# Early zero products as four short ones in place of one f32 product, and fourteen more of them

## What was changed

The six early `keep` stages (up to about 25 us) that had counts divisible by 4 are written as counts below 4, so that each f32 zero product becomes four bf16 ones of 256 columns. In the stretch ahead of `router_fold`, 16 units become 22. A new stage `pad` puts bf16 zero products of one column, four before `centre` and four after. The later `keep` stages stay as they were. Only TensorE's sequence is touched.

```diff
-    fold_qk ctx_T.0 keep.1.4 ctx_T.1 x_T.0 x_T.1 keep.3.4 queries.0 queries.1 scores.0 fold_vo scores.1 values.0 fold_bias tern_total probs_T.0
-    keep.1.4 attended.0 probs_T.1 values.1 keep.0.4 keep.0.12 router_fold keep.0.4 ctx_T.2 ctx_T.3 attended.1 x_T.2 x_T.3 queries.2 queries.3 centre
-    x1_T.0 x1_T.1 scores.2 scores.3 logits.0 logits.1 b2_order probs_T.2 values.2 probs_T.3 choice_T.0 values.3 choice_T.1 attended.2 attended.3
+    fold_qk ctx_T.0 keep.1.3 keep.1.1 ctx_T.1 x_T.0 x_T.1 keep.3.3 keep.3.1 queries.0 queries.1 scores.0 fold_vo scores.1 values.0 fold_bias
+    tern_total probs_T.0 keep.1.3 keep.1.1 attended.0 probs_T.1 values.1 keep.0.3 keep.0.1 keep.0.3 keep.0.3 keep.0.3 keep.0.3 keep.0.3 keep.0.3
+    router_fold keep.0.3 keep.0.1 ctx_T.2 ctx_T.3 attended.1 x_T.2 x_T.3 queries.2 queries.3 pad.0.4 centre pad.0.4 x1_T.0 x1_T.1 scores.2 scores.3
+    logits.0 logits.1 b2_order probs_T.2 values.2 probs_T.3 choice_T.0 values.3 choice_T.1 attended.2 attended.3 gather.0 gather.1 keep.2.1 x1_T.2
...
+    def pad(unit):
+
+        bank, count = unit
+        for _ in range(count):
+            pe.matmul((A + Bk)[bank][:, 0:1], w.idle[:, 0:P], w.idle[:, 0:1], start=True, stop=True)
```

More of the change, by code:

```diff
@@ L72 @@
 PE_ORDER = """
-    fold_qk ctx_T.0 keep.1.4 ctx_T.1 x_T.0 x_T.1 keep.3.4 queries.0 queries.1 scores.0 fold_vo scores.1 values.0 fold_bias tern_total probs_T.0
-    keep.1.4 attended.0 probs_T.1 values.1 keep.0.4 keep.0.12 router_fold keep.0.4 ctx_T.2 ctx_T.3 attended.1 x_T.2 x_T.3 queries.2 queries.3 centre
-    x1_T.0 x1_T.1 scores.2 scores.3 logits.0 logits.1 b2_order probs_T.2 values.2 probs_T.3 choice_T.0 values.3 choice_T.1 attended.2 attended.3
-    gather.0 gather.1 keep.2.1 x1_T.2 hidden.0.0 logits.2 x1_T.3 logits.3 choice_T.2 hidden.0.1 keep.1.3 choice_T.3 gather.2 hidden_T.0.0 gather.3
@@ new lines @@
+    tern_total probs_T.0 keep.1.3 keep.1.1 attended.0 probs_T.1 values.1 keep.0.3 keep.0.1 keep.0.3 keep.0.3 keep.0.3 keep.0.3 keep.0.3 keep.0.3
+    router_fold keep.0.3 keep.0.1 ctx_T.2 ctx_T.3 attended.1 x_T.2 x_T.3 queries.2 queries.3 pad.0.4 centre pad.0.4 x1_T.0 x1_T.1 scores.2 scores.3
+    logits.0 logits.1 b2_order probs_T.2 values.2 probs_T.3 choice_T.0 values.3 choice_T.1 attended.2 attended.3 gather.0 gather.1 keep.2.1 x1_T.2
+    hidden.0.0 logits.2 x1_T.3 logits.3 choice_T.2 hidden.0.1 keep.1.3 choice_T.3 gather.2 hidden_T.0.0 gather.3 hidden_T.0.1 results.0.0 hidden.1.0
@@ new lines @@
+    results.0.1 results.0.2 results.0.3 keep.3.4 hidden.1.1 hidden_T.1.0 c_T.0 c_T.1 hidden_T.1.1 results.1.0 results.1.1 scatter.0 results.1.2 c_kv.0
+    results.1.3 scatter.1 c_kT.0 c_T.2 c_T.3 c_kv.1 rounded_T.0 q_project.0 c_kv.2 scatter.2 scatter.3 rounded_T.1 c_kT.1 q_T.0 keep.7.2 q_project.1
+    c_kv.3 c_kT.2 scores0.0 keep.1.7 q_T.1 scores1.0 rounded_T.2 rounded_T.3 c_kT.3 scores0.1 q_project.2 keep.2.4 q_project.3 max_T.0 keep.0.3
+    scores1.1 keep.0.1 weights0.0 q_T.2 q_T.3 scores0.2 max_T.1 weights1.0 weights0.1 scores1.2 scores0.3 weighted.0 keep.4.1 weights1.1 max_T.2
@@ L85 @@
+    scores1.3 weights0.2 heads_T.0 weighted.1 max_T.3 weights1.2 heads_T.1 weights0.3 keep.0.2 weighted.2 keep.0.1 weights1.3 heads_T.2 keep.0.8
+    weighted.3 keep.0.5 heads_T.3 keep.0.9 o_rounded_T.0 o_rounded_T.1 keep.2.2 o_rounded_T.2 o_project.0 o_project.1 o_project.2 x3_T.0 x3_T.1
+    keep.0.8 o_rounded_T.3 joint.0 x3_T.2 o_project.3 joint.1 joint.2 x3_T.3 base.0 joint.3 base.1 base.3 base.2 down_T.0 down_T.1 up.0 down_T.2
+    down_T.3 up.1 up.2 up.3
 """
@@ L727, in up @@
         pe.matmul(A[t][:, 0:D], w.dnT[t][0:NR], w.wu[:], start=False, stop=True, skip_group_check=True).then_inc(s.up, 1)
-    stages = dict(keep=keep, fold_qk=fold_qk, fold_vo=fold_vo, fold_bias=fold_bias, tern_total=tern_total, router_fold=router_fold, centre=centre, b2_order=b2_order,
+    stages = dict(keep=keep, pad=pad, fold_qk=fold_qk, fold_vo=fold_vo, fold_bias=fold_bias, tern_total=tern_total, router_fold=router_fold, centre=centre, b2_order=b2_order,
                   ctx_T=ctx_T, x_T=x_T, queries=queries, values=values, scores=scores, probs_T=probs_T, attended=attended, x1_T=x1_T,
```

## The program it belongs to

```python
# x, ctx: (32, 128, 256) f32; four layers, each added to x
x = x + L0_xattn(ctx, ctx, layernorm(x))        # one head of 256, softmax over 128 keys
x = x + L0_ffn(layernorm(x))                    # for each group of 32 tokens each expert takes its argmax token
x = x + L1_xattn(layernorm(x), ctx)             # 16 query heads, 8 kv heads, ternary weights, 8-bit activations
x = x + L1_ffn(layernorm(x))                    # dense W, plus one of four low-rank branches by top-1 of a router
```

## Baseline

| | |
|---|---|
| median of 3 runs | 114.97 us (114.67 to 115.24) |
| the profiled execution | 114.61 us |
| span of the slowest core in it | 112.8 us (cores: 112.1 to 112.8) |
| mean granted TensorE clock of the cores | 0.990 to 1.000 |
| TensorE (PE) busy | 102.3 us, 91%, 1095 instructions |
| its weight loads (PEld) | 71.7 us, 64%, 1095 instructions |
| VectorE (DVE), ScalarE (ACT), GpSimd (POOL) busy | 79.2, 62.3, 48.7 us |
| zero products in the profile | 24 bf16 at the start, 36 records of f32, the other bf16 ones |

### One profiled run, no edit

How to read it: one execution, slowest core, us unless ns; L and a number is a source line. 1 busy time by engine, 2 the same in 40 slices (tenths; PEclk the granted TensorE clock), 3 DMA queues, 4 the chain that set the end, 5 groups by cost and what they waited for, 6 DMA issues and landing times.

```text
span 112.8 us, 3007 instructions; the slowest of 8 cores (112.1 to 112.8 us)
## 1 busy us (share of the span) xinstructions
PE 102.3 (91%) x1095; PEld 71.7 (64%) x1095; DVE 79.2 (70%) x252; ACT 62.3 (55%) x171; POOL 48.7 (43%) x131
## 2 busy tenths in 40 slices
PE   6989989979999889999999989798889998899980
PEld 4676977857895566685864546466656565469650
DVE  2042199688789549824497878999679769788761
ACT  4005142208873921742232799999989976764720
POOL 6813065943560397620000987831012328446500
PEclk9999999999999999999999999999999999999996
DMA  2899999999999980003553630000000000000014
GB/s 55 259 245 294 344 388 329 334 349 321 265 312 360 419 302 26 0 6 99 144 141 93 189 91 0 9 0 0 6 0 0 6 0 0 0 0 0 9 47 140
DMA packets 6780, 15.73 MB, mean 139 GB/s; under 512 B 927, under 2 KB 5102, under 8 KB 5742
## 3 DMA queue, kind: packets, MB, share of 16 engines
q1 hardware_dynamic: 6622, 15.53, 43.4%
q10 hardware_dynamic: 144, 0.00, 0.1%
HBM read 12.91 MB, written 0.52 MB: 119 GB/s over the span
## 4 chain that ended last, share of the span: by engine, by line
PE 51%; DVE 23%; ACT 7%; POOL 5%; issue 5%; DMA 5%; POOLq 1%; DVEq 0%
DMA wqk<-in_wqk 5%; DVE mx L1342 4%; PE bank_B L491 4%; PE bank_B L560 4%; PE bank_A L581 3%; PE bank_A L560 3%; PE bank_B L581 3%; PE bank_A L500 3%; PE bank_A L386 2%; PE bank_A L402 2%; PE bank_B L645 2%; PE bank_B L416 2%; DVE ob L1368 2%; ACT chosen L803 2%; PE bank_A L612 2%
## 5 line engine op out<-in xcount | busy, mean ns | idle before, releaser
L402 PE MATMUL bank_A<-idle 128*128 128x256 f32 x36 | 10.2, 391 | 0.0
L776 ACT ACTIVATE arena<-bank_A 128x256 f32<-128x256 f32 x4 | 1.4, 384 | 11.0 <-PE bank_A L386 11.0
L386 PE MATMUL bank_A<-ident,arena 128*128 128x128 f32 x32 | 6.1, 288 | 1.1 <-ACT arena L748 0.5
L402 PEld LDWEIGHTS bank_A<-idle 128*128 128x128 f32 x36 | 6.0, 191 | 1.3 <-issue 0.8
L946 POOL TENSOR_SCALAR x_rms<-f_mv 128x1 f32<-128x1 f32 x4 | 1.0, 239 | 13.5 <-DVE f_mv L1116 13.2
L386 PEld LDWEIGHTS bank_A<-ident,arena 128*128 128x128 f32 x32 | 3.4, 140 | 4.2 <-ACT arena L748 1.9
L1342 DVE TENSOR_REDUCE mx<-bank_A 128x4 f32<-128x512 f32 x8 | 5.5, 685 | 0.8 <-PE bank_A L645 0.8
L1342 DVE TENSOR_REDUCE mx<-bank_B 128x4 f32<-128x512 f32 x8 | 5.4, 683 | 0.9 <-PE bank_B L645 0.9
L396 PE MATMUL bank_B<-idle 128*128 128x256 bf16 x24 | 4.7, 385 | 1.0 <-DVE idle L1101 1.0
L874 ACT ACTIVATE arena<-bank_B,factor 128x512 f32<-128x512 f32 x8 | 5.3, 688 | 0.3 <-PE bank_B L673 0.2
L874 ACT ACTIVATE arena<-bank_A,factor 128x512 f32<-128x512 f32 x8 | 5.4, 689 | 0.1
(11 more groups left out here) (263 smaller groups left out, 334.6 us busy)
## 6 DMA issues: line engine op xcount, KB each, us to landing
w<-in_w SPq DMA_DIRECT2D x8, 1024.0 KB, 19.8
chosen<-wvo_in SPq DMA_DIRECT2D x8, 128.0 KB, 2.5
chosen<-staged SPq DMA_DIRECT2D x8, 128.0 KB, 2.4
tern_in<-in_tern SPq DMA_DIRECT2D x1, 768.0 KB, 8.0
b<-in_b SPq DMA_DIRECT2D x5, 128.0 KB, 16.8
wqk<-in_wqk SPq DMA_DIRECT2D x1, 512.0 KB, 5.3
x<-in_x SPq DMA_DIRECT2D x4, 128.0 KB, 5.1
ctx<-in_ctx SPq DMA_DIRECT2D x4, 128.0 KB, 6.5
```

The lines of the kernel that those rows point to most:

```text
L386: mm = pe.transpose(bank[:, c * P:(c + 1) * P], t[:, c * P:(c + 1) * P], w.ident[:])
L402: pe.matmul(bank[:, 0:D], zeros, zeros.unsqueeze(1).to_broadcast([P, DC, P]), start=True, stop=True)
```

## Expected

TensorE itself was taken to mostly bound the kernel where the change acts; 0.1 + 0.45 = 0.55 us later at the logits, perhaps a third lost in gaps, gave +0.35 us: 115.3 us, between 114.6 and 116.0.

## Measured

New time over old: 1.0043, so close to no change.

The changed kernel takes 115.59 us (median) against 114.97 us; the ratio is 1.0043, with a 95% interval of 1.0026 to 1.006, so about 0.5 us slower. Run again later, it gave 1.0052 (1.0026 to 1.0077). A few disturbed executions are left out of these comparisons.

What follows compares the result with a forecast made beforehand.

Steps and rivals of the forecast that it cites:

- Replacing an f32 zero product by four bf16 ones moves no time: In the zero products before router_fold: four f32 products take 0.43 us each, four bf16 ones also 0.43 us.
- Six more products in the wait overrun it by about 0.1 us: Before router_fold: six new bf16 products take 0.66 us, filling TensorE's 0.56 us idle and overrunning by about 0.1 us.
- The eight short ones cost 0.25 to 0.8 us, likeliest 0.45: Around centre, which followed queries without a gap: one-column bf16 products at 0.03 to 0.10 us each, likeliest 0.45 us together.
- So 0.55 us later at the logits: At the logits: overrun of 0.1 us plus 0.45 us for the short products makes 0.55 us later.
- the discount: After the logits: most of the delay reaches the end, perhaps a third is lost in gaps, leaving +0.35 us.
- The clock has nothing to give: From 12 to 38 us: the clock was already granted in full, so no gain from it.
- The rival: Idle before router_fold loses clock without the profiler; closing it returns about 1 us, about 114.2 us; faster by over 0.5%: 0.17.

Runs made afterwards that it cites:

- the split alone: Changed kernel with only the eight early f32 zero products made four bf16 ones each, without six extra and eight short products, against the kernel before: ratio 1.0008.

## Looking back

### Why the forecast was right, and which steps missed

**The cause.** The loss comes from eight bf16 zero products of one column, four before and four after the product that sums the columns of the router's weights. They stand where TensorE went from one product to the next without a wait. With these eight taken out, the changed kernel took 114.60 us (median), with a ratio of 0.9989 to the kernel before (0.9967 to 1.0011); with them, on the same chip, 115.59 us and 1.0052 (1.0026 to 1.0077). In the traces they delay the stages behind them by 0.33 us on every core, and nothing behind absorbs it: on cores without a later disturbance TensorE took, from the product behind the first logits to its last end, 77.30 to 77.33 us with the eight alone in the kernel before and 77.28 to 77.36 us in the changed kernel without them. The same eight put into the 0.56 us wait ahead of the router's fold cost nothing that could be measured (0.9998, 0.9967 to 1.003), with the same number of instructions.

**The forecast of 115.3 us, between 114.6 and 116.0.** Measured: 115.59 us and, as a ratio, +0.5 us. Time, direction and mechanism hold, though the sum came close to it by two errors that cancel; the terms, one by one:

- *Replacing an f32 zero product by four bf16 ones moves no time.* Right on TensorE: sixteen bf16 products took 1.91 us where four f32 ones took 1.89, and with the split alone nothing was later at 32 us. It missed a side effect: a stall at 44 us that cost the kernel before up to 0.46 us on four of eight cores cost 0.5 to 0.8 us on four cores with the split alone (told in the last section). The mean over the cores of the span, first to last instruction, rose by 0.21 us (standard error 0.08), with a ratio of 1.0008 (0.998 to 1.0037).
- *Six more products in the wait overrun it by about 0.1 us.* 0.04 us measured: with the zero products starting at 20.67 us in both, the router's fold started at 23.16 in place of 23.12 us.
- *The eight short ones cost 0.25 to 0.8 us, likeliest 0.45.* This term was mis-sized: 0.33 us. A kernel with sixteen of them on each side gave 0.025 us for each, below the bounds of 0.03 to 0.10 us, of which only the upper one came from a row. Eight are then 0.20 us; the other 0.13 us stands in the work around them. The summing product holds its follower back by 1.27 in place of 1.20 us, and some 0.04 us more follow in the next stages. Why these 0.13 us arise is open: no run took them apart. The Trainium skill, "TensorE: Matmul & The Clock Gate", section on the back-to-back issue gap, puts a floor of about 25 ns under a warm product of 1 to 64 columns; the trace agrees with 25 ns.
- *So 0.55 us later at the logits, of which a third is lost in gaps.* Measured 0.37 us there. The step that failed is the discount: with the short products the changed kernel takes 77.37 us (77.42 in another profile) from there to its last product, without them 77.38 us, so no third of the delay was lost. Too large a delay and too large a discount cancelled (0.35 forecast at the end, against 0.37 in the stretch); that part of the hit is luck.
- *The clock has nothing to give; the way to a faster kernel would be clock lost in the idle time ahead of the fold in executions without the profiler.* The first holds: the granted clock was 1.00 from 24 to 30 us in both kernels. The rival fell, as the microsecond given back would be a ratio of about 0.991: with that wait filled and the short products left out the ratio was 0.9989 (0.9967 to 1.0011), and the mean granted clock over the executions 0.9925 against 0.9929 for the kernel before.

**What stays open.** The loss on the device is 0.5 to 0.6 us and the traces explain 0.37, of which 0.33 are the short products. The mean span of the cores rose by 0.41 us (112.47 to 112.88, standard error 0.07), which 0.37 explains within the noise; what remains lies in the slowest core. It may be the spread of that core, as the cores of one profile reach the zero products ahead of the fold 0.8 to 2.3 us apart, but this was not shown. Nor was it settled why the eight short ones alone, added to the kernel before, moved the mean span by 0.34 us and yet gave a ratio of 1.0001 (0.9976 to 1.0026).

### What to carry to other kernels

A filler instruction was free here only inside a wait that the trace showed at that place. Look for a wait between the two products that it is to stand between; where they already followed one another, it was paid in full. Where a loss of a few tenths of a microsecond drowns in the spread of the device time, compare the stages of each core from a common mark in the trace: here that agrees within 0.02 us for the 11 us behind the mark, and no longer once stalls and late transfers differ from core to core. A change in the number of instructions also moved a stall, so a control with the same count in a harmless place is worth a run.

### What the runs showed of the hardware that was not expected

**A stall that moves with the instruction count.** On four of eight cores the kernel before stalled in the last group of the first pair's hidden products (the experts' first product, at 44 us). The row in which TensorE goes on, with the one ahead of it, from the timelines of three kernels; first the kernel before (core 5):

```profile
42.35 1.74 PE L560 MATMUL bank_B<-w,chosen 128*32 128x128 f32 x56
44.31 0.43 PE L560 MATMUL bank_B<-w,chosen 128*32 128x128 f32 x8 [0.23 <-issue]
```

with the eight short products alone, 16 instructions more (core 2):

```profile
42.43 1.52 PE L566 MATMUL bank_B<-w,chosen 128*32 128x128 f32 x48
44.18 0.64 PE L566 MATMUL bank_B<-w,chosen 128*32 128x128 f32 x16 [0.23 <-issue]
```

and with the split alone, 32 instructions more (core 4):

```profile
42.27 1.30 PE L567 MATMUL bank_B<-w,chosen 128*32 128x128 f32 x40
44.18 0.86 PE L567 MATMUL bank_B<-w,chosen 128*32 128x128 f32 x24 [0.60 <-issue]
```

The stall has 56, 48 and 40 products ahead of it, on all four cores that stalled in each of these profiles, and 48 again with the eight short products in the wait (two cores), which are the same 16 instructions more. With 8 more products and 8 more weight loads before it, the stall comes 8 products (and their loads) earlier. So it sits at a fixed instruction of TensorE's stream, as a fetch of code would.

The transfers of the queue that the profile calls `instruction` (q8) bear this out. With the split alone, the four cores that stalled have one that begins between 41.4 and 42.1 us; the page of the DMA queues for 41 to 43 us shows it on core 4:

```profile
q8 instruction: 1, 0.02, 3.7%
```

On the other four cores it began before 39.9 us. In all eight profiles, 21 of 64 cores had such a transfer begin between 41.1 and 42.5 us, and 15 of these took 0.07 to 0.83 us more in the stretch with these products; of the other 43 none took over 0.02 us more. With 44, 60 and 108 instructions more the transfer began by 40.7 us or not before 43.3 us, and no core stalled there. Full data queues are not needed at that moment: two cores of the kernel before lost 0.39 and 0.46 us with the DMA engines 12 and 14% busy from 42 to 44 us. Why the transfer comes too late on some cores is open.

The Trainium skill, "Runtime: NRT & Kernel Launch", section on instruction fetch mechanics, says that code is refilled in blocks of 16 KiB (256 instructions) and that a boundary is mostly hidden. The size agrees (each of the nine q8 transfers moved 16 KiB, 0.15 MB in all), but here the crossing is not always hidden. The stretch with these products took 9.18 us undisturbed, up to 9.64 us on a core of the kernel before and 10.01 us with the split alone. This hides part of a gain or a loss: from the start of the zero products ahead of the fold to TensorE's last end, the changed kernel lost 0.37 us and got back some 0.2 us of these stalls in the mean of its first profile (88.78 against 88.58).

**A late transfer that also shortens the next stretch.** In both profiles of the changed kernel the scatter stages, which put the results of the experts back in order, waited for the transfer of the last results. The stretch from the first scatter to the first turning of the queries (q_T.0) took 9.74 to 10.24 us on all 16 cores, against 9.58 us undisturbed. The kernel before has this too, on four of eight cores (10.01 to 10.23 us), and the changed kernel without the short products on one. On all these cores the next stretch, up to the first weighted stage, took about 12.34 in place of 12.70 us: TensorE's waits there for ScalarE and VectorE shrank from 0.35 and 0.42 to 0.21 us each. The gain does not grow with the delay, so the two stretches together went from 0.2 us shorter than undisturbed (9.74) to 0.3 us longer (10.24). Whether the change makes these late transfers more frequent is open.
